# Relative-position attention with an fp4 feed-forward layer: the stages after the attention moved into the next block's turns

## The chip, the cores and the metric

The kernel runs on one core of a Trainium2 chip. The metric is the device time of one execution in microseconds (us). Before the change three runs gave a median of 1003.06 us (1002.17 to 1003.11). One further execution was taken with the hardware profiler; all rows below are of that one.

Engines: PE is TensorE (PEld its weight loads), DVE is VectorE, ACT is ScalarE, POOL is GpSimd, SP is SyncE, which issues DMAs. Each runs its own program in order, and they wait for one another through semaphores.

## What is computed

The input x is 2048 tokens of 128 channels; attention has 16 heads of 8 channels. Cut to what matters, the reference is:

```python
term1 = einsum('bhqd,bhkd->bhqk', Q, K)
term2 = einsum('bhqd,kd->bhqk', Q, r)            # r: sinusoids of the distance
scores = (term1 + term3 + rel_shift(term2 + term4)) / sqrt(8)
attn = softmax(scores); out = einsum('bhqk,bhkd->bqhd', attn, V) @ Wo + bo
x = layernorm(x + out)
gate, y = fp4_linear(x, w_gate), fp4_linear(x, w_up)      # 128 -> 352
x = layernorm(x + fp4_linear(silu(gate) * y, w_down))     # 352 -> 128
```

`rel_shift` moves row q of the position scores by its distance and lets what runs over the end spill from the next row; one cell between both parts is zero-padded. `fp4_linear` rounds both operands to fp4 in blocks of 16: divide by the block's scale (its largest magnitude / 6), round to the grid 0, 0.5, 1, 1.5, 2, 3, 4, 6, multiply sign and scale back in.

## The kernel before, in words

**Head** (`program`, L154). x is projected, keys and queries are turned by sinusoids, split into bfloat16 parts and written to DRAM, from where SP loads them as stacks for one head at a time (`load_stack`, L136).

**Turns** (`attention`, L377). The queries are cut into four blocks of 512 (`NQ`), and a unit is one head of one block: 64 units. One turn of the loop over units has nine places. In each of places 0 to 7 TensorE computes one half (1024 keys) of the scores of 128 queries, queries on partitions (`max_half`, L507); it goes into one of two PSUM slots of two banks, and VectorE reduces it to a row maximum (`max_half`, L692: L700 with the strip that masks the diagonal, L705 without). Place 8 is the extra block: the spilt scores nearest the diagonal (`max_extra`, L533, with the mask product at L547), in a slot as well; VectorE reduces it (L711) and then takes the negated maximum of all (`neg`, L715). GpSimd splits that into two bfloat16 parts (`shift`, L762), TensorE transposes them in place 3 of the next turn (`turn_shift`, L551), ScalarE copies them (`copy_shift`, L649), SP puts them into the query stack as two more rows, and so the second computation of the scores, keys on partitions, comes out with the maximum already subtracted. That one is done in 17 pieces of 128 keys by 512 queries (`scores`, L559, two pieces a place, from place 6 of the next turn on, `pieces_by` at L433), each in one of three PSUM banks (`piece`, L391). ScalarE takes the exponential (`exps`, L642, L647) into one of ten buffers `et`. GpSimd sets the cells around the diagonal of four or five pieces and of the seventeenth to zero (`mask`, L773: L780, L783, L788, L790). TensorE multiplies by the values (`values`, L588, L601) four pieces later (`values_by`, L450) into one bank for four heads; ScalarE copies that bank to `o_raw` after four units (`take_values`, L656, L659).

The order in each engine is the one that the loops over units and places write out. A bank of the ring of three is free for TensorE again when ScalarE has finished with the item three back (`piece_taken`).

**After the turns** the feed-forward weights are quantized by VectorE and GpSimd (`Fp4`, L99) and transposed.

**Tail** (`finish`, L826). `o_raw` of all heads is transposed (L951), the denominators are finished, and then four blocks of 512 tokens pass through the stages in the hand-written order `ORDER` (L920): mean over values (`attend`), its transpose and the output product (L967, L977), first layer norm, fp4 of x (L117 to L133, with the signed scales from GpSimd), its transpose (L986), gate and up products (L996), Silu on ScalarE (L1044), the product `hid` (L1225), magnitudes and signs (L1053, L1054), fp4 of two tiles of `hid` at a time, transposes (L1007), the down product (L1017), second layer norm, store. One block's stage stands between those of its neighbours, so that the engines overlap.

Of the kernel before, what the change touches and what calls it, by code (L numbers as in the profile page):

```python
# [14 lines left out]
DK = C // H  # L15
# [24 lines left out]
ETS = 10  # L40
SLOTS = 2
# [4 lines left out]
def constants():  # L46
# [23 lines left out]
    masks = np.stack([np.eye(128), np.where((c <= low + 1) & (c < 32), NEG, 0)], 1).astype(bf)  # L70
# [15 lines left out]
W_COLS = 2 * 3 * 128 + INNER  # L86

# [9 lines left out]


class Fp4:  # L99

    def __init__(self, sb, name, width):
        nb = width // BLK
        self.top = sb(name + "_top", [128, nb], F32)
        self.scl = sb(name + "_scl", [128, nb], F32)
        self.inv = sb(name + "_inv", [128, nb], F32)  # L110
        self.a = sb(name + "_a", [128, width], F32)
        self.low = sb(name + "_low", [128, width], F32)
        self.high = sb(name + "_high", [128, width], F32)
        self.ss = sb(name + "_ss", [128, width], F32)

    def dve(self, dve, link, dst, mag, scaled, signed, signed_count, ready):
        link(dve.tensor_reduce(self.top[:], blocks(mag), AX.X, ALU.max))  # L117
        dve.tensor_scalar(self.scl[:], self.top[:], 1.0 / 6.0, 1e-12, ALU.mult, ALU.max).then_inc(scaled[0], 1)
        dve.wait_ge(*scaled)
        link(dve.reciprocal(self.inv[:], self.scl[:]))  # L120
        link(dve.tensor_scalar(self.inv[:], self.inv[:], TIE_DOWN, None, ALU.mult))  # L121
        link(dve.tensor_tensor(blocks(self.a[:]), blocks(mag), wide(self.inv[:], BLK), ALU.mult))  # L122
        link(dve.tensor_scalar(self.low[:], self.a[:], 1.0, HALF_GRID, ALU.min, ALU.add))  # L123
        link(dve.tensor_scalar(self.a[:], self.a[:], 1.0, None, ALU.max))
        link(dve.scalar_tensor_tensor(self.high[:], self.a[:], MIDS_C, self.a[:], ALU.mult, ALU.subtract))  # L125
        link(dve.scalar_tensor_tensor(self.high[:], self.a[:], MIDS_C, self.high[:], ALU.mult, ALU.subtract))  # L126
        link(dve.scalar_tensor_tensor(self.a[:], self.low[:], HALF_GRID + 1, self.high[:], ALU.subtract, ALU.add))  # L127
        dve.wait_ge(signed, signed_count)
        dve.tensor_tensor(dst, self.a[:], self.ss[:], ALU.mult).then_inc(ready, 1)  # L129

    def pool(self, pool, sgn, scaled, scaled_count, signed):
        pool.wait_ge(scaled, scaled_count)
        pool.tensor_tensor(blocks(self.ss[:]), blocks(sgn), wide(self.scl[:], BLK), ALU.mult).then_inc(signed, 1)  # L133
# [20 lines left out]
def program(nc, a, out):  # L154
# [3 lines left out]
    with ExitStack() as ctx:  # L158
# [8 lines left out]
        masks = sb("masks_sb", [128, 2, 128], BF16)  # L167
        eye32 = sb("eye32", [128, 128], F32)
        nat = sb("nat", [128, T, 4 * C], F32)
# [4 lines left out]
        borow = sb("borow", [128, C], F32)  # L174
        wguT = sb("wguT", [128, 2, 384], F32)
        wdT = sb("wdT", [128, 3, 128], F32)

        o_raw = sb("o_raw", [128, NQ, H, 128], F32)

        early = o_raw[:].rearrange("p q h c -> p (q h c)")  # L180
        zprod = early[:, 0:S].rearrange("p (t c) -> p t c", c=C)
        xT = early[:, S:2 * S + 1]
        until_finish = ctx.enter_context(ExitStack())
        qst = sb("qst", [128, STACKS, 2, QB], BF16, until_finish)
        kst = sb("kst", [128, STACKS, 2, S], BF16, until_finish)
        w1 = sb("w1", [128, 2 * C], F32, until_finish)
        w2 = sb("w2", [128, 2 * C], F32, until_finish)
        urow = sb("urow", [128, C], F32, until_finish)

        strip = sb("strip", [128, 2048], F32, until_finish)  # L190
# [21 lines left out]
        with ExitStack() as pre:  # L212
# [9 lines left out]
            term = early[:, 5 * 1024:6 * 1024].rearrange("p (n c) -> p n c", n=2)  # L222
            res = early[:, 6 * 1024:6 * 1024 + 1536].rearrange("p (n c) -> p n c", n=3)
            prt = sbp("prt", [128, 3, 3, S + 1], BF16)

            with nc.Block() as block:
# [38 lines left out]
                def _(pe):  # L265
                    def by_token(t):

                        if t >= 2:
                            pe.wait_ge(nat_taken, t - 1)
                        pe.matmul(banks[:, 6 + t % 2, 0:256], xT[:, 128 * t:128 * t + 128], w1[:],  # L270
                                  start=True, stop=True)
                        pe.matmul(banks[:, 6 + t % 2, 256:512], xT[:, 128 * t + 1:128 * t + 129], w2[:],
                                  start=True, stop=True).then_inc(nat_done, 1)
# [19 lines left out]
                def _(act):  # L293
# [15 lines left out]
                    def by_token(t):  # L309
                        act.wait_ge(nat_done, t + 1)  # L310
                        act.copy(nat[:, t, :], banks[:, 6 + t % 2, :]).then_inc(nat_taken, 1)
# [61 lines left out]
        attention(nc, ctx, a, out, banks, masks, eye32, nat, mx, nshift, xb, part_k, part_q, xb_in, borow, wguT, wdT,  # L373
# [3 lines left out]
def attention(nc, ctx, a, out, banks, masks, eye32, nat, mx, nshift, xb, part_k, part_q, xb_in, borow, wguT, wdT,  # L377
# [33 lines left out]
    z_done = sem("z_done")  # L411
    w_pad = sem("w_pad")
    w_in = sem("w_in")
    w_mag_done = sem("w_mag_done")
    w_sgn_done = sem("w_sgn_done")
    w_scaled = sem("w_scaled")
    w_signed = sem("w_signed")
# [852 lines left out]
```

## Time and profile before

| what | value |
|---|---|
| median of three runs | 1003.06 us |
| the profiled execution's own time | 1001.47 us |
| its span, first to last instruction | 999.7 us |
| TensorE busy | 847.4 us, 85% of the span |
| VectorE busy | 810.9 us, 81% |
| ScalarE busy | 740.2 us, 74% |
| GpSimd busy | 289.5 us, 29% |
| mean granted TensorE clock | 0.918 |

The shares are averages over a head, the 64 turns, a drain and the tail, in which different engines are at their limit; the rows by stage tell more. Matmuls are pipelined and their records overlap, so a sum of their durations is more than the time that they take; what one costs is read from the distance of starts. The granted clock is given as a share of 2.4 GHz.

### The profile page before, as it was taken

The numbers are of one execution on the slowest core, as the hardware profiler recorded it, in microseconds if no ns is written. First come the engines' busy times: TensorE is split into PE (matmuls) and PEld (weight loads), VectorE is DVE, ScalarE is ACT, GpSimd is POOL, SyncE is SP. The second block draws the span as 40 slices with busy tenths as digits, with TensorE's granted clock in tenths as the row PEclk, the third lists the DMA queues.
The fourth block names the chain that finished last, engine by engine and source line by source line (L and its number), as shares of the span: only waits on it lengthen the run. The fifth ranks groups of instructions, "written<-read, shape, count | busy, mean of one in ns | idle before, by whom it ended". The sixth has DMA issues, their size and how long they took to land. (4 is left out here: it accounts for less than half of the span.)

```text
span 999.7 us, 50105 instructions
## 1 busy us (share of the span) xinstructions
PE 847.4 (85%) x21425; PEld 636.6 (64%) x21425; DVE 810.9 (81%) x1225; ACT 740.2 (74%) x1374; POOL 289.5 (29%) x1002
## 2 busy tenths in 40 slices
PE   4759999999999999999999999999999973453252
PEld 2416777777777777777777777777777753242242
DVE  4358989889898889898888988898988935689784
ACT  4517989889898989898888989898989852332321
POOL 3362233322232322223233323223322241112211
PEclk9758999999999999999999999999999987675775
DMA  9731112221122211122211122222122000000000
GB/s 241 214 94 50 53 51 58 58 60 54 52 54 56 63 56 55 52 56 58 61 54 53 52 56 61 57 57 53 52 55 63 13 6 0 1 0 0 12 10 21
DMA packets 38970, 54.23 MB, mean 54 GB/s; under 512 B 8921, under 2 KB 30361, under 8 KB 38553
## 3 DMA queue, kind: packets, MB, share of 16 engines
q1 hardware_dynamic: 35840, 48.86, 17.6%
q8 instruction: 172, 2.82, 1.2%
q10 hardware_dynamic: 2912, 2.19, 0.9%
q14 instruction: 46, 0.37, 0.1%
HBM read 44.98 MB, written 5.77 MB: 51 GB/s over the span
## 5 line engine op out<-in xcount | busy, mean ns | idle before, releaser
L647 ACT ACTIVATE et<-banks 128x512 f32<-128x512 f32 x1088 | 645.5, 599 | 79.2 <-PE banks L575 30.4
L575 PE MATMUL banks<-qst,kst 98*32 98x512 bf16 (+3 forms) x4864 | 423.0, 347 | 0.3 <-DMA qst<-shT 0.3
L700 DVE CUSTOM_DVE_ANT_0 masked_scores<-banks,strip 128x1024 bf16<-128x1024 f32 x272 | 333.1, 1225 | 58.0 <-PE banks L528 37.2
L601 PE MATMUL banks<-et,vst 128*32 128x128 f32 x8704 | 349.5, 272 | 7.8 <-ACT o_raw L659 5.5
L705 DVE TENSOR_REDUCE mx<-banks 128x1 f32<-128x1024 f32 x240 | 293.9, 1225 | 34.6 <-PE banks L522 15.3
L601 PEld LDWEIGHTS banks<-et,vst 128*32 128x32 f32 x8704 | 260.6, 109 | 66.9 <-ACT et L647 15.2
L522 PE MATMUL banks<-kst,qst 96*32 96x512 bf16 (+13 forms) x2560 | 189.6, 341 | 13.2 <-DMA qst<-parts_q 7.2
L528 PE MATMUL banks<-kst,qst 96*32 96x512 bf16 (+11 forms) x2496 | 193.5, 348 | 2.4 <-DVE mx L711 2.0
L575 PEld LDWEIGHTS banks<-qst,kst 98*32 98x32 bf16 x4864 | 161.1, 96 | 34.2 <-ACT et L647 2.6
L522 PEld LDWEIGHTS banks<-kst,qst 96*32 96x32 bf16 x2560 | 78.1, 97 | 53.5 <-issue 30.7
L528 PEld LDWEIGHTS banks<-kst,qst 96*32 96x32 bf16 x2496 | 79.0, 98 | 35.8 <-DVE mx L705 3.3
L788 POOL TENSOR_TENSOR et<-zeros 128x4 f32<-128x4 f32 x64 | 13.0, 204 | 237.6 <-ACT et L647 237.6
L783 POOL TENSOR_SCALAR_AFFINE_SELECT et<-et 128x128 f32<-128x128 f32 x256 | 72.7, 284 | 0.0
L780 POOL TENSOR_TENSOR et<-zeros 1x1 f32<-1x1 f32 x240 | 47.5, 198 | 45.1 <-ACT et L647 41.4
L1007 PE MATMUL banks<-eye,hq 128*128 128x128 f32 (+1 forms) x48 | 12.3, 384 | 56.9 <-DVE hq L129 51.7
L780 POOL TENSOR_TENSOR spare<-zeros 1x1 f32<-1x1 f32 x64 | 11.8, 185 | 142.1 <-ACT et L647 142.1
L1084 ACT COPY hqT<-banks 128x256 f32<-128x256 f32 x16 | 6.0, 372 | 55.0 <-PE banks L1007 55.0
L1007 PEld LDWEIGHTS banks<-eye,hq 128*128 128x128 f32 (+1 forms) x48 | 6.5, 178 | 62.6 <-DVE hq L129 54.5
L790 POOL TENSOR_SCALAR_AFFINE_SELECT et<-et 128x508 f32<-128x508 f32 x64 | 42.6, 666 | 0.0
L765 POOL CAST nhl<-neg 128x4 bf16<-128x4 f32 x64 | 11.9, 185 | 86.6 <-DVE neg L715 86.2
L1114 POOL TENSOR_SCALAR var<-var 128x4 f32<-128x4 f32 x8 | 1.8, 224 | 101.4 <-ACT square L1061 101.4
L986 PE MATMUL banks<-eye,xq 128*128 128x128 f32 x16 | 4.5, 435 | 28.4 <-DVE xq L129 28.4
(141 smaller groups left out, 745.5 us busy)
## 6 DMA issues: line engine op xcount, KB each, us to landing
kst<-parts_k SPq DMA_DIRECT2D x128, 96.0 KB
kst<-parts_k SPq DMA_DIRECT2D x128, 64.0 KB
qst<-parts_q SPq DMA_DIRECT2D x128, 48.0 KB
kst<-parts_k SPq DMA_DIRECT2D x128, 32.0 KB
qst<-parts_q SPq DMA_DIRECT2D x128, 32.0 KB
parts_q<-prt SPq DMA_DIRECT2D x21, 128.0 KB, 4.7
turn_sb<-turn SPq DMA_DIRECT2D x8, 256.0 KB, 8.0
qst<-parts_q SPq DMA_DIRECT2D x128, 16.0 KB
```

Source lines behind the costliest of these rows:

```text
L522: ins = pe.matmul(o[rows, 0:cut[g]], qst[0:SCORE_ROWS, r, 0, q], kst[0:SCORE_ROWS, r, 0, j0:j0 + cut[g]], start=True, stop=(cut[g] == 512) ...
L528: ins = pe.matmul(o[rows, cut[g]:512], qst[0:SCORE_ROWS, r, 1, q], kst[0:SCORE_ROWS, r, 1, j0 + cut[g]:j0 + 512], start=(cut[g] == 0), sto ...
L575: ins = pe.matmul(o[32 * g:32 * g + 32, cols], kst[0:STACK_ROWS, r, v, j], qst[0:STACK_ROWS, r, v, cols], start=(cols.start == 0), stop=(c ...
L601: ins = pe.matmul(pv_bank[32 * x:32 * x + 32, out_cols], vst[:, u % 3, jb, :], et[:, g, 128 * x:128 * x + 128], start=(p == 0), stop=(p == T),
L647: act.activation(et[:, n % ETS, :], piece(m), ACT.Exp, scale=SCALE).then_inc(piece_taken, 1)
L700: dve.tensor_tensor_reduce(out=masked_scores[:, e % SLOTS, :], in0=slot(e), in1=strip[:, at:at + 1024], scale=1.0, scalar=-3.0e38, op0=ALU ...
L705: dve.tensor_reduce(dst, slot(e), AX.X, ALU.max).then_inc(slot_taken[e % SLOTS], 1)
L780: pool.tensor_tensor(cell, zeros[0:1, 0:1], zeros[0:1, 0:1], ALU.add).then_inc(masked, 1)
L783: pool.affine_select(tile, tile, [[1, 128]], ALU.is_ge, 0.0, base=0, channel_multiplier=-1) \
L788: pool.tensor_tensor(four[:, :, 127:128].rearrange("p n c -> p (n c)"), zeros[:], zeros[:], ALU.add).then_inc(masked, 1)
L790: pool.affine_select(four[:, :, 0:127], four[:, :, 0:127], [[0, TILES], [-1, 127]], ALU.is_ge, 0.0, base=-2, channel_multiplier=1).then_in ...
L1007: ins = pe.transpose(banks[0:w, 6, 128 * c:128 * c + 128], hq[:, n % 2, INNER * i + r0:INNER * i + r0 + w], eye32[:])
```

## The change

The tail of blocks 0 to 2 moves into the turns of the next block. `PLACES` gives each stage its place, counted from the first place of the next block (nine to a turn, 144 to a block; negative ones lie in the block itself); `AT` sorts them into the loops, and every engine runs them there. All stages that need a PSUM bank (`BANK_STAGES`) take one of the ring of three, in the order written in `ring`, and ScalarE copies each bank to SBUF. Elementwise work of these stages goes to GpSimd, in fp4 steps of two or so instructions; VectorE keeps the block scales, reciprocals and layer-norm statistics (`bn_stats`). Silu becomes gate x (1 + tanh(gate / 2)) / 2. The weights are quantized by GpSimd and transposed in the turns of block 0. The last block's stages follow the turns in the order `LAST`, elementwise work on VectorE. The diagonal of the 16 key pieces is masked by TensorE products that add -1e30 to the scores; GpSimd masks the seventeenth only. The extra block takes a bank of the ring instead of a slot; ScalarE copies it to SBUF, and VectorE reduces it from there. The lag of the value products goes from 4 pieces to 6. In the head, queries and keys by token are copied apart from the values, two copies for one.

The diff, cut to its core (`finish`, `Fp4` and the old order go; the bodies of the stages are those of the tail unless shown):

```diff
+LAG = 6
+    first = np.where((p < 32) & (((p == 0) & (c == 0)) | ((c >= 1) & (c <= p))), NEG, 0)
+    masks = np.stack([np.eye(128), np.where((c <= low + 1) & (c < 32), NEG, 0), np.where(p < 32, first, np.where(c < p, NEG, 0))],
+                     1).astype(bf)
...
+    PLACES = {("values", 0): -88, ("values", 1): -52, ("values", 2): -16, ("shifts", 0): 0, ("ez", 0): 1,
+              ("next", 0): 2, ("next", 2): 3, ("values", 3): 21, ("den", 0): 22, ("rden", 0): 24, ("mean", 0): 25,
+              ("mean", 2): 26, ("mean_T", 0): 30, ("wo", 0): 32, ("sum1", 0): 33, ("sum1", 2): 34,
+              ("stats1", 0): 37, ("stats1", 1): 38, ("stats1", 2): 39, ("stats1", 3): 40, ("rstd1", 0): 41,
+              ("norm1", 0): 42, ("norm1", 2): 43, ("x_parts", 0): 47, ("x_scale", 0): 49}
+    PLACES.update({("xq", y, k): 50 + 2 * k for y in (0,) for k in range(5)})
+    PLACES.update({("xq", 2, k): 60 + 2 * k for k in range(5)})
+    PLACES[("xq_T", 0)] = 73
+    PLACES.update({("gate", y): 75 + 2 * y for y in range(TILES)})
+    PLACES.update({("up", y): 76 + 2 * y for y in range(TILES)})
+    PLACES.update({("hid", y): 78 + 2 * y for y in range(TILES)})
+    PLACES.update({("h_parts", 0): 84, ("h_scale", 0): 86, ("h_parts", 2): 90, ("h_scale", 2): 92})
+    PLACES.update({("hq", y, k): 87 + 9 * y + 2 * k - (k == 4) for y in range(TILES) for k in range(5)})
+    PLACES.update({("hq_T", y): 99 + 9 * y for y in range(TILES)})
+    PLACES.update({("down", y): 101 + 9 * y for y in range(TILES)})
+    PLACES.update({("sum2", y): 102 + 9 * y for y in range(TILES)})
+    PLACES.update({("stats2", y): 106 + 9 * y for y in range(TILES)})
+    PLACES.update({("rstd2", 0): 134, ("norm2", 0): 135, ("norm2", 2): 136})
+    W_PLACES = {("w_scale", 0): 18, ("w_T", 0): 90, ("w_T", 1): 92, ("w_T", 2): 94}
+    W_PLACES.update({("w_quant", y, k): 24 + 12 * y + 2 * k for y in range(4) for k in range(5)})
...
     def values_by(n):
-        due = n - 4
+        due = n - LAG
...
+        def quantize(eng, dst, m, s, width, side, first, ready, count, total, steps):
+            if 0 in steps:
+                link(eng, eng.tensor_tensor(blocks(a_), blocks(m), wide(inv[:, side, blk], BLK), ALU.mult))
+                eng.tensor_scalar(low, a_, 1.0, HALF_GRID, ALU.min, ALU.add)
+            if 1 in steps:
+                eng.tensor_scalar(c_, a_, 1.0, MIDS_C, ALU.max, ALU.mult)
+                link(eng, eng.tensor_scalar(a_, a_, 1.0, None, ALU.max))
+            if 2 in steps:
+                link(eng, eng.tensor_tensor(a_, c_, a_, ALU.subtract))
+                link(eng, eng.tensor_tensor(a_, c_, a_, ALU.subtract))
+            if 3 in steps:
+                link(eng, eng.tensor_scalar(low, low, HALF_GRID + 1, None, ALU.subtract))
+                link(eng, eng.tensor_tensor(a_, a_, low, ALU.add))
+            if 4 in steps:
+                link(eng, eng.tensor_tensor(blocks(c_), blocks(s), wide(scl[:, side, blk], BLK), ALU.mult))
+                eng.tensor_tensor(dst, a_, c_, ALU.mult).then_inc(ready, count)
...
                 def max_extra(u):
-                    e = half_use(u, EXTRA)
-                    take_slot(e)
+                    m = ring["extra", u]
+                    if m >= 3:
+                        pe.wait_ge(piece_taken, m - 2)
+                    o = piece(m)
...
+                        if i0 < 128 * p + 128 <= i0 + QB:
+                            lead = 1 if cut > 0 else 0
+                            for g in range(4):
+                                rows = slice(32 * g, 32 * g + 32)
+                                k0, k1 = (1 - lead, 32) if g == 0 else (0, 32 * g + 32)
+                                at = cut - 1 if g == 0 else cut
+                                ins = pe.matmul(o[rows, at + k0:at + k1], m_ahead[:, rows], eye[:, k0:k1],
+                                                start=False, stop=True, skip_group_check=True)
+                        elif 128 * p == i0 + QB:
+                            ins = pe.matmul(o[0:32, QB - 1:QB], m_ahead[:, 0:32], eye[:, 0:1],
+                                            start=False, stop=True, skip_group_check=True)
...
                     pe.wait_ge(piece_taken, ring["score", n] + 1)
-                    pe.wait_ge(masked, masked_by(n))
+                    if p == T:
+                        pe.wait_ge(masked, u + 1)
...
+                        if u < UNITS and i == EXTRA:
+                            max_extra(u)
+                        for key, b in AT.get((u, i), []):
+                            stage(key, b)
                         if scored < due:
                             scores(scored)
...
+                def copy_extra(u):
+                    m = ring["extra", u]
+                    act.wait_ge(piece_ready, m + 1)
+                    if u >= 2:
+                        act.wait_ge(neg_done, u - 1)
+                    act.copy(extra[:, u % 2, :], piece(m)[:, 0:128]).then_inc(piece_taken, 1)
...
+                    elif name == "gate":
+                        if b > 0 or y >= 2:
+                            act.wait_ge(hid_done, TILES * b + y - 1)
+                        act.activation(tanh[:, y % 2, :], o[:, 0:INNER], ACT.Tanh, scale=0.5)
+                        act.copy(gate[:, y % 2, :], o[:, 0:INNER]).then_inc(piece_taken, 1)
...
+                    dve.wait_ge(piece_taken, ring["extra", u] + 1)
+                    dve.tensor_reduce(mx[:, u % H, tiles, 2], extra[:, u % 2, :].rearrange("p (n c) -> p n c", n=TILES),
+                                      AX.X, ALU.max).then_inc(extra_done, 1)
...
+                def scales(m, width, side, ready):
+                    link(dve, dve.tensor_reduce(top[:, side, blk], blocks(m), AX.X, ALU.max))
+                    link(dve, dve.tensor_scalar(scl[:, side, blk], top[:, side, blk], 1.0 / 6.0, 1e-12,
+                                                ALU.mult, ALU.max))
+                    link(dve, dve.reciprocal(inv[:, side, blk], scl[:, side, blk]))
+                    dve.tensor_scalar(inv[:, side, blk], inv[:, side, blk], TIE_DOWN, None, ALU.mult) \
+                        .then_inc(ready, 1)
```

## Rows read from the trace of the kernel before

**Rows 1.** The page, busy tenths of TensorE and its granted clock in 40 slices.

```profile
PE   4759999999999999999999999999999973453252
PEclk9758999999999999999999999999999987675775
```

**Rows 2.** Windows: length, then busy us (count) of PE, PEld, DVE, ACT, POOL; PEclk, DMA, GB/s.

```profile
73.00:795.80 722.80, 712.40 (x20452) 545.35 (x20452) 642.57 (x899) 643.39 (x1137) 213.14 (x918) 0.99 0.20 54
795.80:821.60 25.80, 18.25 (x438) 12.17 (x438) 10.88 (x12) 16.65 (x35) 10.69 (x24) 0.95 0.01 3
821.60:999.70 178.10, 74.89 (x336) 56.70 (x336) 124.86 (x271) 52.12 (x154) 31.61 (x33) 0.66 0.02 7
```

**Rows 3.** One line's instructions (L715): ns min/median/max, first and last start.

```profile
L715 DVE TENSOR_REDUCE neg<-mx x64: 169/170/172, 73.0 to 795.8; 128x4 f32<-128x16 f32 x64
```

**Rows 4.** Waits from 100 to 780 us: us in total, times, longest.

```profile
PEld banks L522 <- issue: 20.5, 59, 0.5
...
PE banks L601 <- ACT o_raw L659: 5.5, 15, 0.4
```

**Rows 5.** Timeline of the drain: a one-cell mask of GpSimd, the last copy of `o_raw`.

```profile
803.00 1.24 POOL L780 TENSOR_TENSOR et<-zeros 1x1 f32<-1x1 f32 x1
...
815.59 0.59 ACT L659 COPY o_raw<-banks 128x512 f32<-128x512 f32 x1 [1.56 <-PE banks L601]
```

**Rows 6.** Timeline before the first turn: a long GpSimd product beside VectorE's maxima.

```profile
61.57 4.52 POOL L797 TENSOR_TENSOR o_raw<-nat 128x2048 f32<-128x2048 f32 x1
...
62.62 1.23 DVE L700 CUSTOM_DVE_ANT_0 masked_scores<-banks,strip 128x1024 bf16<-128x1024 f32 x1
```

**Rows 7.** Groups by form, ScalarE: count, busy us, mean ns, idle before.

```profile
L647 ACT ACTIVATE et<-banks 128x512 f32<-128x512 f32 x1088 | 645.5, 599 | 79.2 <-PE banks L575 30.4
...
L1044 ACT ACTIVATE gate<-banks 128x352 f32<-128x352 f32 x16 | 7.0, 455 | 17.0 <-PE banks L996 16.8
...
L1053 ACT ACTIVATE h_mag<-hid 128x704 f32<-128x704 f32 x8 | 6.3, 789 | 0.6 <-DVE hid L1225 0.6
...
L1044 ACT ACT_TABLE_LOAD x1 | 1.3, 1283 | 0.0
```

**Rows 8.** Timeline of TensorE around one extra block: start, us, what.

```profile
403.66 0.27 PE L542 MATMUL banks<-kst,qst 96*32 96x32 bf16 x15
...
403.76 0.23 PE L547 MATMUL banks<-masks_sb 128*32 128x128 bf16 x3
...
403.81 0.42 PE L575 MATMUL banks<-qst,kst 98*32 98x128 bf16 x8
```

**Rows 9.** Timeline of TensorE in the tail, f32 products at full clock.

```profile
893.05 1.06 PE L977 MATMUL banks<-wo,attT 128*128 128x128 f32 x8
893.95 2.53 PE L996 MATMUL banks<-wguT,xqT 128*128 128x352 f32 x8
```

**Rows 10.** Groups by form, VectorE's fp4 steps over 704 columns.

```profile
L121 DVE TENSOR_SCALAR h_fp_inv<-h_fp_inv 128x44 f32<-128x44 f32 x8 | 8.8, 1096 | 0.3
...
L122 DVE TENSOR_TENSOR h_fp_a<-h_mag,h_fp_inv 128x704 f32<-128x704 f32 x8 | 7.1, 892 | 0.3
...
L117 DVE TENSOR_REDUCE h_fp_top<-h_mag 128x44 f32<-128x704 f32 x8 | 7.0, 880 | 6.0 <-ACT h_sgn L1054 6.0
...
L123 DVE TENSOR_SCALAR h_fp_low<-h_fp_a 128x704 f32<-128x704 f32 x8 | 4.2, 527 | 0.3
```

**Rows 11.** The same view, GpSimd.

```profile
L790 POOL TENSOR_SCALAR_AFFINE_SELECT et<-et 128x508 f32<-128x508 f32 x64 | 42.6, 666 | 0.0
...
L133 POOL TENSOR_TENSOR h_fp_ss<-h_sgn,h_fp_scl 128x704 f32<-128x704 f32 x8 | 11.1, 1386 | 28.6 <-DVE h_fp_scl L118 28.6
```

**Rows 12.** Timeline of the tail: `att` and `xqT` of the first block, the last `hq`.

```profile
834.54 0.69 DVE L1169 TENSOR_TENSOR att<-zv,rden 128x512 f32<-128x512 f32 x1
...
854.10 0.59 ACT L1077 COPY xqT<-banks 128x512 f32<-128x512 f32 x1 [7.93 <-PE banks L986]
...
984.60 0.89 DVE L129 TENSOR_TENSOR hq<-h_fp_a,h_fp_ss 128x704 f32<-128x704 f32 x1
```

More of the change, by code:

```diff
@@ L86 @@
 W_COLS = 2 * 3 * 128 + INNER
+PAIR = 2 * INNER
 def blocks(ap):
@@ new lines, in attention @@
+    AT = {}
+    for b in range(NQ):
+        for name, place in PLACES.items():
+            if b < NQ - 1 or place < 0:
+                AT.setdefault(divmod((EXTRA + 1) * H * (b + 1) + place, EXTRA + 1), []).append((name, b))
+    for name, place in W_PLACES.items():
+        AT.setdefault(divmod(place, EXTRA + 1), []).append((name, 0))
+    order = ["shifts", "ez", "next", "values", "den", "rden", "mean", "mean_T", "wo", "sum1", "stats1", "rstd1",
+             "norm1", "x_parts", "x_scale", "xq_T"]
@@ new lines, in attention, with shifting @@
+    BANK_STAGES = ("values", "mean_T", "wo", "xq_T", "gate", "up", "hq_T", "down", "w_T")
+    ring = {}
+    def shifting(u, i):
+        return (0 < u < UNITS and i == SHIFT_AT) or (u == UNITS and i == 0)
+    for u in range(UNITS + 2):
+        for i in range(EXTRA + 1):
+            if shifting(u, i):
+                ring["shift", u - 1] = len(ring)
+            if u < UNITS and i == EXTRA:
+                ring["extra", u] = len(ring)
+            for key, b in AT.get((u, i), []):
+                if key[0] in BANK_STAGES:
+                    ring[key, b] = len(ring)
+            for n in range(pieces_by(u, i - 1) if i else pieces_by(u - 1, EXTRA), pieces_by(u, i)):
+                ring["score", n] = len(ring)
@@ new lines, in attention @@
+        y1 = shared[:, 1536:2048]
+        x1 = sb("x1", [128, TILES * C], F32, att)
+        xq = sb("xq", [128, TILES * C], F32, att)
+        xqT = sb("xqT", [128, TILES * C], F32, att)
+        y2 = sb("y2", [128, TILES * C], F32, att)
+        yo = sb("yo", [128, TILES * C], F32, att)
+        top = sb("top", [128, 2, 72], F32, att)
+        scl = sb("scl", [128, 2, 72], F32, att)
+        inv = sb("inv", [128, 2, 72], F32, att)
+        six = sb("six", [128, 6], F32, att)
+        stats = [sb(f"stats{n}", [128, TILES, 2], F32, att) for n in range(2)]
@@ new lines, in attention @@
+        rstd = [sb(f"rstd{n}", [128, TILES], F32, att) for n in range(2)]
+        q_a = sb("q_a", [128, PAIR], F32, att)
+        q_low = sb("q_low", [128, PAIR], F32, att)
+        q_c = sb("q_c", [128, PAIR], F32, att)
+        mag = sb("mag", [128, 2, PAIR], F32, att)
+        sgn = early[:, 0:2 * PAIR].rearrange("p (n c) -> p n c", n=2)
+        hid = early[:, 2 * PAIR:4 * PAIR]
+        hq = early[:, 4 * PAIR:5 * PAIR]
+        tanh = sb("tanh", [128, 2, INNER], F32, att)
+        gate = sb("gate", [128, 2, INNER], F32, att)
```

901 lines of the change are left out of this document (381 added, 520 removed).

## The prediction, made before the changed kernel ran

> **What bounds the kernel now.** I read the page's slices first. TensorE is full from the fourth slice to the thirty-second, at nine tenths or more of its clock from the fifth, and never again [rows 1]. So there are two kernels in one: turns, then a tail. The table by stage puts numbers to it: from 73.0 to 795.8 us TensorE is busy 712.4 of 722.8 us, with VectorE and ScalarE at 89% (642.6 and 643.4) and GpSimd at 29%; in the last 178.1 us TensorE has 74.9 and VectorE 124.9 us, and the clock is at 0.66 [rows 2]. The reductions that end each turn (`neg`) fall 64 times between 73.0 and 795.8 [rows 3]: a turn takes 722.8 / 63 = 11.47 us, a ninth of it (a place) 1.27. The list of waits shows what TensorE still loses there: its first weight load of a turn stands idle 20.5 us over 59 turns, 0.35 each, because `max_extra` holds one of the two slots until VectorE has read it; a further 5.5 us go to ScalarE's copies of `o_raw` [rows 4]. The last of these copies ends at 815.59 + 0.59 = 816.2 [rows 5]. That divides the span: head 73.0, turns 722.8, drain 20.4, tail 183.5.
>
> The change thus moves three quarters of the tail from a stretch where engines wait for one another into one where TensorE has no room and two others have a ninth.
>
> **The turn itself.** Removed: the 0.35 us, as the extra scores go to one of the three banks and ScalarE frees it. VectorE then waits for ScalarE's copy, but `max_extra` is issued at the start of place 8 and VectorE first has half 7 to reduce (1.23 [rows 6]), which covers the copy (at most a 128-column share of 0.60 [rows 7]). Without that cover the old wait comes back: bound 0 to 0.35, I take 0.35. Added: masks on TensorE for four pieces of 17, four products each, and one of a single column. The nearest row is the extra block's own: its four 128-column masks start at 403.76 and the next scores at 403.81, 0.05 us [rows 8]. With the weight loads I take 0.06 x 4 + 0.03 = 0.27; bounds 0.20 and 0.45. So a turn goes to 11.39, over 63 turns **-5 us**. GpSimd's masks leave, all but one per turn; they hid behind the lag of the value products, which grows from four to six pieces, so their going gives nothing in the turns.
>
> **Later stages in the turns, one block.** TensorE issues 36 transposes, 4 output products, 12 down products and 8 gate and up products. An f32 product is two records: eight of 128 columns took 1.06 us at full clock, eight of 352 columns 2.53 [rows 9], 0.13 and 0.32 each, the last one's end included. (36 + 8 + 24) x 0.13 + 16 x 0.32 = **14.0 us**, all on the path, since TensorE is the bound.
>
> Each of the 23 stages goes from 32-wide tiles to full-width ones and back. No row has that in a full stream. Nothing is one bound; the other is that what overlaps today is exposed: the masks' records last 0.23 us though the next begin 0.05 later, so some 0.17 each way [rows 8]. The prices above already hold one last record per stage, so I take 0.07 a stage, **1.6 us**. The Trainium skill's page TensorEngine Tiling (Array Packing), section Key Properties, says that changing the tiling mode drains the TensorE. By that rule the upper bound holds; it is a rival below.
>
> ScalarE gets about 16 us a block: 512 columns cost 0.60, 352 columns 0.46, 704 columns 0.79 [rows 7]. Four tanh with a copy each and four up copies are 5.5; `x_parts` and two `h_parts` 4.4; nine copies of transposed and product banks some 6. Spread out this is 1.0 a turn beside 643.4 / 64 = 10.1, plus 0.25 for the extra copy: 11.4, no more than TensorE's. A gate and an up place together cost ScalarE about 3.7 and TensorE 3.8, so neither adds to the other. But `h_parts` are 1.57 us in one go, and TensorE is ahead by three banks only. I let it cross 0.3 of each burst: 0.9 + 2 x 1.3 = **3.5 us**.
>
> VectorE gets some 11 us. The h scale is a reduction of 0.88, two short steps (0.6 by my estimate) and a multiply that took 1.10 for 44 elements beside a GpSimd product [rows 10], 2.6 us in one go, twice; the x scale by its width 2.0; eight statistics at about 0.45. TensorE can be one half ahead, so I take 1.0 off each burst, and off the four statistics that stand in neighbouring places: 2 x 1.6 + 1.0 + 0.8 = **5.0 us**.
>
> GpSimd takes the elementwise work. A two-input step over 352 columns costs half of 1.39, 0.7 to 0.8, and a one-input step at the pace of the 508-column select (0.67) about 0.5 [rows 11]. An fp4 tile of ten steps is 6.8 us against nine places, 11.4; a block some 60 us against 16 turns, 182. It fits, with two to three places between each last step and the TensorE stage that wants it. Does it slow VectorE's maxima? A 2048-column GpSimd product lasted 4.52 us beside maxima that kept their 1.23 [rows 6]. So I cost it at nothing but the round trip GpSimd to ScalarE for `ez`, **0.5 us**. If that cover goes, `turn_shift` is what is late next, as `shift` stands behind these steps in GpSimd's queue.
>
> Sum: 14.0 + 1.6 + 3.5 + 5.0 + 0.5 = 24.6, say 25 a block, **+75 us** for three. Block 0 carries three early value transposes, the weights' transposes and their 2.3 us scale: **+5**. On SP three stores and the `wo` load join; a store waits for `norm2` at place 136, behind it stands `shift(u+1)`, and its data are there a turn earlier: nothing.
>
> **Drain.** Today VectorE quantizes the weights here, and GpSimd's one-cell masks take 1.24 instead of 0.2 us beside it [rows 5]; TensorE waits on them. Both are gone: 20.4 to about 18, **-2.4**.
>
> **The last block alone.** From the copy of `o_raw` to `att`: transposes, denominators, two products, about 3.4 (estimate). From `att` (835.2) to the end of the `xqT` copy (854.7) the first block of before took 19.5 [rows 12]; ten fp4 steps instead of seven add 1: 20.5. Then VectorE carries all: four `hid` of three steps (1.2 each), two scales (1.8 without GpSimd beside them), two fp4 passes of six two-input steps at 0.89 and four one-input steps at 0.53 (7.5 [rows 10]): 23.4, with about 6 for the first gate and two waits for `h_parts`: 29.5. From the last `hq` (985.5) to the end took 14.2 [rows 12]; by single tiles 2.4 less: 11.8. Together 65 (bounds 59 to 76) against 183.5: **-118.5**.
>
> **Sum.** 999.7 - 5 + 75 + 5 - 2.4 - 118.5 = 953.8 us of span. The profiled execution's own time is 1.8 over its span, the median 1.6 over that: **957 us**.
>
> **Rivals.**
> 1. Bursts hide: the slots and banks absorb what I let cross, and only TensorE's 14.0 stays. 957 - 3 x 11 = 924. For it: VectorE and ScalarE have a tenth free. Against: they have it only on average.
> 2. The wait moves: VectorE, now with the stages' work, still holds each turn's first half, and the 0.35 stays: 957 + 22 = 979.
> 3. Every tile-width switch drains: 23 x 3 x (0.34 - 0.07) = 19 more, 976. Against: the one transpose in today's turns, 8 wide, stands before no wait of that kind in the list [rows 4]. It is what the Trainium skill's rule on tiling modes (TensorEngine Tiling (Array Packing), Key Properties) would make of this change.
> 4. Tanh and Exp do not share a table: eight loads a block at 1.28 us [rows 7] on a ScalarE that is nearly full, 24 x 1.28 = 31, 988. The Trainium skill's page ScalarE: Activation LUTs, section Table sets: the hidden batching unit, puts both in one set; no run here shows it.
> 5. Slower: engines in order take turns instead of overlapping. Each stage passes TensorE, ScalarE and VectorE by the same ring of three banks; if every stage holds up the others, a block costs 14 + 16 + 11 = 41 and more, not 25: 957 + 50 = 1007. It decides from 25 + 46 / 3 = 40 us a block. Against it: the stages sit places apart, and most of them use another engine's free tenth.
>
> **How the numbers follow.** Forecast 0.55, rival 1 0.14, rival 2 0.11, rival 3 0.06, rival 4 0.03, rival 5 0.11. The forecast's own range, with tail and masks at their bounds, is 935 to 980. The range reaches from rival 1, with the tail's lower bound, past rival 4: 915 to 998. A measurement of this kernel tells 0.2% (2 us) from no change. Faster is all but rival 5 and a little of rival 4: 0.88; same 0.02; slower 0.10.
>
> **What would show it.** `neg` last at about 871 us, then 18 and 65. Turns of block 0 at 11.4 to 11.7, of the others at 12.9 on average, longest where gates stand (place 75 on) and where the scales do. No idle before the first weight load of a turn. TensorE over 98% in the turns; GpSimd near 45%; VectorE's maxima at 1.23. One table load. I am wrong if the turns show a new repeated wait of TensorE (on `xq_done`, `hq_done`, `shift_done`, or a bank), if the first 16 turns are slower than 11.8, or if the tail is over 76.

## The result, and the profile after

The changed kernel takes 961.97 us (median of four runs, 960.17 to 962.35) against 1002.71 us for the kernel before beside it: ratio 0.9589, 95% interval 0.9577 to 0.9601. Its profiled execution took 962.23 us over a span of 960.5 us, 39.2 us less than the span of 999.7 before.

The page, busy tenths of TensorE and its granted clock in 40 slices, to be laid beside [rows 1]:

```profile
PE   4667999999999999999999999999999999999233
PEclk9767999999999999999999999999999999999665
```

TensorE is now full up to the 37th slice, not the 32nd, and three slices are left of the stretch in which it has little to do. The same three stages as in [rows 2], in the same columns, and the reductions that end the turns, as in [rows 3]:

```profile
73.70:875.20 801.50, 778.75 (x21741) 637.63 (x21741) 667.44 (x990) 688.05 (x1321) 370.81 (x646) 0.99 0.18 50
875.20:892.80 17.60, 15.95 (x477) 11.31 (x477) 0.12 (x1) 15.18 (x33) 2.16 (x6) 1.00 0.07 18
892.80:960.50 67.70, 20.87 (x72) 15.18 (x72) 40.06 (x86) 13.96 (x35) 4.21 (x7) 0.60 0.01 4
```

```profile
L1002 DVE TENSOR_REDUCE neg<-mx x64: 169/170/172, 73.7 to 875.2; 128x4 f32<-128x16 f32 x64
```

The turns grew from 722.8 to 801.5 us, the drain went from 20.4 to 17.6 and the tail from 183.5 to 67.7: +78.7, -2.8 and -115.8, with 0.7 more in the head, make the -39.2. The trade is the one that was forecast. VectorE and ScalarE took in work (667.4 and 688.1 us), but in longer turns their shares fell, from 89% to 83 and 86%; TensorE is at 97.2%.

A turn is not one length any more. By the starts of the 64 reductions, in the blocks after the first it runs from 10.8 to 17.2 us (turns of a block are counted from 0 to 15 below; the windows are of the third block). One window a turn, in the same columns (turn 7, without stages; turn 5, with the x scale; turn 8, with `xq_T`, three gate and three up stages; turns 9 and 10, with the fp4 scales of `hid`):

```profile
545.38:556.71 11.33, 11.33 (x352) 10.85 (x345) 10.27 (x14) 10.30 (x21) 6.71 (x13) 1.00 0.20 58
520.16:532.81 12.65, 11.69 (x350) 8.73 (x345) 11.38 (x18) 11.09 (x22) 5.95 (x11) 1.00 0.18 55
556.71:573.90 17.19, 16.91 (x350) 9.82 (x343) 10.29 (x15) 12.86 (x29) 6.08 (x11) 1.00 0.21 52
573.90:589.48 15.58, 15.21 (x397) 10.26 (x393) 11.61 (x18) 14.15 (x28) 8.58 (x14) 1.00 0.11 33
589.48:602.95 13.47, 11.64 (x323) 8.38 (x312) 11.62 (x19) 10.95 (x22) 11.81 (x16) 1.00 0.13 35
```

The plain turn has no idle TensorE, and takes 11.32 us as the rule; before, its like took 11.28. In the gate turn (17.19) TensorE is busy nearly to the end too. In the last of these turns it stands idle for 1.8 us. The last two have to be read together: `neg` is VectorE's instruction, the scales before it make it late, and TensorE is then already in the next turn (397 records in the one, 323 in the other).

The waits from 100 to 860 us (total, times, longest), to be laid beside [rows 4]:

```profile
PEld banks L785 <- ACT et L880: 16.4, 15, 1.4
...
PE banks L785 <- ACT o_raw L899: 11.0, 15, 1.1
...
PEld banks L691 <- issue: 1.3, 3, 0.5
```

The row of 20.5 us ahead of the turn's first weight load is down to 1.3, as forecast, and yet the plain turn is no shorter. The row of 5.5 us on the copies of `o_raw` has doubled. No wait of TensorE on a step of GpSimd is in the list. The page gives GpSimd 43%, VectorE's maxima take 1.22 us (1.23 before), and there is one table load:

```profile
L285 ACT ACT_TABLE_LOAD x1 | 1.3, 1283 | 7.4 <-issue 7.4
```

### The profile page after: what moved, and what is told of

It reads as the page before. It is cut to its first block, busy times and chain, and to the rows that moved or that the text cites. A ratio compares the mean times of both kernels' runs of the same rounds, so it can differ in the third digit from the quotient of the medians.

```text
span 960.5 us, 51108 instructions
## 1 busy us (share of the span) xinstructions
PE 858.6 (89%) x22497; PEld 686.8 (72%) x22497; DVE 740.4 (77%) x1120; ACT 746.3 (78%) x1452; POOL 411.3 (43%) x686
## 4 chain that ended last, share of the span: by engine, by line
PE 72%; DVE 13%; ACT 5%; issue 4%; DMA 3%; POOL 2%; SPq 1%; POOLq 0%; DVEq 0%; ACTq 0%
PE banks L785 22%; PE banks L746 20%; PE banks L697 10%; PE banks L691 10%; DVE masked_scores L987 3%; DVE mx L992 3%; ACT et L880 2%; PE banks L792 2%; PE banks L823 2%; DMA turn_sb<-turn 2%; PE banks L833 1%; PE banks L766 1%; DVE top L1008 1%; PE banks L756 1%; ACT o_raw L899 1%
## 5 line engine op out<-in xcount | busy, mean ns | idle before, releaser
L746 PE MATMUL banks<-qst,kst 98*32 98x384 bf16 (+3 forms) x4864 | 455.7, 348 | 2.9 <-ACT et L880 2.9
L746 PEld LDWEIGHTS banks<-qst,kst 98*32 98x32 bf16 x4864 | 190.9, 96 | 46.8 <-ACT et L880 17.3
L697 PE MATMUL banks<-kst,qst 96*32 96x512 bf16 (+10 forms) x2496 | 206.1, 348 | 3.2 <-DVE mx L992 2.9
L1136 POOL TENSOR_SCALAR_AFFINE_SELECT et<-et 128x512 f32<-128x512 f32 x64 | 40.8, 637 | 285.9 <-ACT et L880 285.1
L691 PEld LDWEIGHTS banks<-kst,qst 96*32 96x32 bf16 x2560 | 93.1, 97 | 38.8 <-DVE mx L987 15.4
L697 PEld LDWEIGHTS banks<-kst,qst 96*32 96x32 bf16 x2496 | 93.7, 98 | 27.6 <-DVE mx L992 8.8
L756 PE MATMUL banks<-masks_sb 128*32 128x128 bf16 (+4 forms) x1024 | 71.7, 201 | 0.0
L1123 POOL CAST nhl<-neg 128x4 bf16<-128x4 f32 x64 | 11.9, 186 | 89.4 <-DVE neg L1002 88.3
L756 PEld LDWEIGHTS banks<-masks_sb 128*32 128x32 bf16 x1024 | 41.4, 96 | 2.2 <-issue 0.3
L1097 POOL TENSOR_SCALAR rstd<-stats 128x4 f32<-128x4 f32 x8 | 1.9, 232 | 67.7 <-DVE stats L1024 67.6
L766 PEld LDWEIGHTS banks<-qst,kst 98*32 98x32 bf16 x1024 | 27.3, 96 | 4.3
L766 PE MATMUL banks<-qst,kst 98*32 98x128 bf16 x1024 | 29.9, 219 | 0.0
L823 PE MATMUL banks<-wguT,xqT 128*128 128x352 f32 x64 | 28.0, 542 | 1.2 <-ACT xqT L924 0.7
L576 POOL TENSOR_SCALAR q_low<-q_a 128x352 f32<-128x352 f32 (+2 forms) x22 | 28.0, 1271 | 1.9
```

The source lines that it names most:

```text
L691: ins = pe.matmul(o[rows, 0:cut[g]], qst[0:SCORE_ROWS, r, 0, q], kst[0:SCORE_ROWS, r, 0, j0:j0 + cut[g]], start=True, stop=(cut[g] == 512) ...
L697: ins = pe.matmul(o[rows, cut[g]:512], qst[0:SCORE_ROWS, r, 1, q], kst[0:SCORE_ROWS, r, 1, j0 + cut[g]:j0 + 512], start=(cut[g] == 0), sto ...
L746: ins = pe.matmul(o[32 * g:32 * g + 32, cols], kst[0:STACK_ROWS, r, v, j], qst[0:STACK_ROWS, r, v, cols], start=(cols.start == 0), stop=(c ...
L756: ins = pe.matmul(o[rows, at + k0:at + k1], m_ahead[:, rows], eye[:, k0:k1], start=False, stop=True, skip_group_check=True)
L766: ins = pe.matmul(o[32 * g:32 * g + 32, q], kst[0:STACK_ROWS, r, 1, j:j + 32], qst[0:STACK_ROWS, r, 1, q], start=(y == 0), stop=(y == TILE ...
L823: pe.matmul(o[:, 0:INNER], xqT[:, cols(y, 1, C)], wguT[:, int(name == "up"), 0:INNER], start=True, stop=True).then_inc(piece_ready, 1)
```

## The experiments

Each is the changed kernel with one edit, in 8 to 10 on top of the edit of experiment 3; the edits are shown by their core, and `...` marks what is left out. The kernel before ran beside them at 1003.27, 1002.94 or 1003.5 us. Experiment 2 leaves work out, 4, 5 and 6 do extra work that no result needs; the others compute the same as the changed kernel.

**1. The extra block back in a slot** (`max_extra` behind half 7, VectorE reads PSUM; no copy by ScalarE).

```diff
-                    m = ring["extra", u]
-                    if m >= 3:
-                        pe.wait_ge(piece_taken, m - 2)
-                    o = piece(m)
+                    e = half_use(u, EXTRA)
+                    take_slot(e)
+                    o = slot(e)
...
```

> The extra block goes back into a slot and VectorE reduces it from PSUM; the rest is the changed kernel. If the change gave back the 0.35 us wait per turn, the plain turn goes from 11.32 to about 11.6 us, the list of waits shows the first weight load of the turns idle again some 0.3 us a turn, and the time rises by 15 to 22 us, to 977 to 984. If the wait was worth little (rival: something else holds the turn at 11.3), plain turns stay within 0.1 us and the time within 5 us of 962.

Measured: 966.82 us (965.7 to 967.58), ratio 0.9642 (0.9624 to 0.9661), 4.9 us over the changed kernel; a plain turn 11.38. Of its waits from 100 to 780 us:

```profile
PEld banks L689 <- issue: 13.0, 35, 0.8
```

The row is back, and it costs 0.06 to 0.08 us a turn. Why so little is to be seen in the kernel before, at the extra block of [rows 8] (timeline; idle time before in brackets):

```profile
404.39 0.15 PEld L522 LDWEIGHTS banks<-kst,qst 96*32 96x32 bf16 x8 [0.44 <-issue]
404.42 0.45 PE L522 MATMUL banks<-kst,qst 96*32 96x512 bf16 x8 [0.19 <-DVE mx L700]
```

The queue of weight loads, which starts ahead of the products, was idle for 0.44 us here while TensorE itself was idle for 0.19. The prediction read the queue that runs ahead. The products' own row stands in the same list as [rows 4], over the same window:

```profile
PE banks L522 <- DVE mx L700: 2.2, 12, 0.2
```

That is 2.2 us beside 20.5. The 4.9 us are the price of the whole move, ScalarE's copy included.

**2. TensorE's masks of the 16 pieces left out.**

```diff
-                        if i0 < 128 * p + 128 <= i0 + QB:
+                        if False:
...
-                        elif 128 * p == i0 + QB:
+                        elif False:
```

> The products that mask the diagonal of the 16 key pieces are left out (these cells then keep their unmasked scores). The plain turn of the changed kernel is 11.32 us; the one before was 11.28 with 0.35 of wait, so the masks should cost 0.39 a turn and not the 0.27 of the forecast: plain turn 10.93, time 25 us lower, about 937. By the forecast's price: 11.05 and 17 us, 945. If another engine holds the turn from there on (ScalarE, VectorE at 10.8), between both.

Measured: 953.41 us (953.07 to 954.88), ratio 0.9514 (0.9492 to 0.9535), 8.6 us less; a plain turn 11.17. The masks cost 0.15 us a turn, below the lower bound of 0.20, and both expectations were too high. With experiment 1 the plain turn adds up: 11.28 before, less 0.06 to 0.08, plus 0.15, is 11.35 to 11.37, and 11.32 was measured.

**3. The bank of values copied two exponentials earlier.**

```diff
-                            late = scored - LAG - 2
+                            late = scored - LAG
```

> ScalarE copies the value bank two exponentials earlier. Every fourth turn is 12.88 us instead of 11.32 in block 0, 1.56 more; before it was 0.76 more. If TensorE stands because ScalarE's copy is late in ScalarE's order, the fourth turns fall to 11.7 to 12.2 us and the time by 8 to 18 us, to 944 to 954. If it stands because the last value products themselves are late, the copy only waits longer in its new place and the time stays within 3 us.

Measured: 949.4 us (948.21 to 949.85), ratio 0.9467 (0.945 to 0.9485), 12.6 us less than the changed kernel. Turns with the copy in block 0 go from 12.88 to 12.17 (0.85 over a plain turn, near the 0.76 of the kernel before), and two rows of its waits are

```profile
PEld banks L785 <- issue: 4.6, 15, 0.4
...
PE banks L785 <- ACT o_raw L899: 0.3, 2, 0.2
```

The turns as a whole shrink by as much, from 801.4 to 790.4 us. So the 11.0 us above were the copy's place in ScalarE's program. With the lag of the value products at six pieces the copy was written behind eight, and ScalarE did two exponentials of 0.6 us first, while the value products of the next group stood at the head of TensorE's queue, waiting for the bank.

**4. One more tile-width switch a turn**: a 128x128 transpose into unused columns of the extra block's bank.

```diff
+                    pe.transpose(o[:, 384:512], eye32[:], eye32[:]).then_inc(piece_ready, 1)
```

> One more 128x128 f32 transpose in every turn, into columns of the extra block's bank that nothing reads. Its own stream is 0.11 us: if a full-width product among 32-wide ones costs only that, 64 x 0.11 = 7 us more, about 969. If each change of tile width drains TensorE (the trace of the changed kernel shows about 0.15 us before and 0.15 to 0.2 after a stage), 64 x 0.4 = 26 us more, about 988, and the plain turn goes to 11.7.

Measured: 985.81 us (984.4 to 986.85), ratio 0.9832 (0.9812 to 0.9851), 23.8 us more; a plain turn 11.71, 0.39 longer. The transpose is the middle line of this timeline of TensorE:

```profile
205.27 0.22 PE L718 MATMUL banks<-masks_sb 128*32 128x128 bf16 x1
205.42 0.33 PE L720 MATMUL banks<-eye 128*128 128x128 f32 x1
205.68 0.40 PE L746 MATMUL banks<-qst,kst 98*32 98x512 bf16 x4
```

Full-width records of 128 columns that follow one another start 0.11 us apart in the trace. Here 0.15 pass before the full-width one starts and 0.26 before the 32-wide ones go on, so of the 0.39 a turn 0.11 are its own stream and 0.28 the two changes of tile width. The change of type, f32 among bf16, is not the price: the 32-wide products of the values are f32 too, and in this trace one of them starts at 205.06, 0.01 us ahead of a bf16 product of the extra block. Of the changed kernel's turns, the one with seven stages (17.19) gives the same price: 5.87 us over a plain turn, of which 4 records at 0.11 and 12 at 0.30 (2.53 us for eight less the last one's 0.45, over seven [rows 9]) are 4.0, and 1.9 are left for seven entries: 0.27 each. One of its gate stages, two records, and what follows:

```profile
563.33 0.86 PE L823 MATMUL banks<-wguT,xqT 128*128 128x352 f32 x2
564.12 0.40 PE L746 MATMUL banks<-qst,kst 98*32 98x512 bf16 x4
```

0.79 us from start to start, where the two records' stream is 0.59. This is what the Trainium skill's page TensorEngine Tiling (Array Packing), section Key Properties, says of a change of the tiling mode, that it drains the TensorE; the trace agrees that a change costs time, 0.28 us for the way in and out. The first weight load of the full-width stage starts only with its product here (205.41 and 205.42), so the runs do not tell whether the time goes to a drain or to a weight load that can't run ahead.

**5. VectorE's scales of x and `hid` computed twice** in the turns' blocks and the last.

```diff
                     blk = slice(0, width // BLK)
+                    if width != W_COLS and ready is not None:
+                        scales(m, width, side, None)
...
```

> VectorE works out the fp4 scales of x and of the hidden tiles twice in a row (four instructions again, some 1.9 us for a hidden pair, 1.5 for x). In the last block's tail this is on the path anyway: 5 us. By the forecast a burst beyond 1.0 us crosses to TensorE in full, so three blocks add 3 x 5.3 = 16 us: 21 in all, 983. If the slots hide the bursts (rival 1): 5 us in all, 967.

Measured: 993.96 us (989.46 to 997.1), ratio 0.9898 (0.9863 to 0.9932). A block takes 218.5 us against 208.0, for 5.5 us of added VectorE work: twice as much is lost. Of the 10.5 us, TensorE is idle for 4.7 and busy for 5.7 more with the same products, as its granted clock fell. Turn 10 of the third block, which took 13.47 us at a clock of 1.00 above, is here

```profile
602.91:621.81 18.90, 15.74 (x322) 10.33 (x312) 14.28 (x23) 10.14 (x20) 13.81 (x17) 0.73 0.11 29
```

Its waits:

```profile
PE banks L691 <- DVE mx L987: 13.2, 8, 3.1
...
ACT et L880 <- PE banks L766: 12.0, 3, 4.0
```

TensorE stands up to 3.1 us before a half's slot, and ScalarE up to 4.0 us for the pieces that it then lacks.

**6. ScalarE's magnitudes and signs computed twice**, the second time into a tile that nobody reads.

```diff
                         act.activation(sgn[:, y // 2, :], hid[:, h], ACT.Sign).then_inc(h_parts, 1)
+                        again(hid[:, h], PAIR)
...
```

> ScalarE takes magnitudes and signs of x and of the hidden pairs once more, into a tile that nothing reads (1.57 us each for a pair, 1.25 for x, 4.4 a block). By the forecast what is beyond 0.3 us of a burst crosses in full: three blocks add 13 us, the tail up to 4: about 978. If TensorE's stages leave ScalarE room (rival 1): within 5 us of 962.

Measured: 978.12 us (976.45 to 978.57), ratio 0.9752 (0.9733 to 0.977). A block takes 213.5 us, 5.5 more for 4.3 us of added work (0.62 twice for x, 0.77 four times). TensorE is idle for 3.3 us more a block and busy for 2.2 more, with a granted clock of 0.89 in turn 10 of the third block. So most of the added work crosses here too, and the clock adds to it.

**7. All fp4 steps of a tile in the place of the first.**

```diff
-    PLACES.update({("hq", y, k): 87 + 9 * y + 2 * k - (k == 4) for y in range(TILES) for k in range(5)})
+    PLACES.update({("hq", y, k): 87 + 9 * y for y in range(TILES) for k in range(5)})
```

(the same for both `xq`)

> The five fp4 steps of a tile stand in GpSimd's queue at one place instead of every second one. A hidden tile is some 10 us of GpSimd in one go, and the split of the maxima (shift) stands behind it: if that matters, turn_shift waits 3 to 6 us in the turns with a hidden tile, four a block, and the time rises by 30 to 60 us. If GpSimd has the room and the lag hides it, within 3 us of 962.

Measured: 1041.43 us (1038.31 to 1042.99), ratio 1.0382 (1.0356 to 1.0408): slower than the kernel before. Turns 10 to 13 of a block take 18 to 19.8 us instead of 13. Of the 27.6 us more a block, 15.8 are idle time of TensorE and 11.8 longer busy time, at granted clocks of 0.82 to 0.91 in these turns. Its waits:

```profile
ACT shT L887 <- PE banks L727: 49.4, 24, 4.2
PEld banks L727 <- POOL nhl L1125: 46.6, 16, 3.9
PE banks L727 <- POOL nhl L1125: 42.1, 16, 3.7
```

L727 is `turn_shift`, and L1125 one of the three instructions of `shift`, which in GpSimd's program stand behind the steps. The steps are longer than thought. GpSimd's groups in the changed kernel:

```profile
L576 POOL TENSOR_SCALAR q_low<-q_a 128x352 f32<-128x352 f32 x15 | 21.0, 1402 | 1.3
...
L579 POOL TENSOR_SCALAR q_a<-q_a 128x352 f32<-128x352 f32 x15 | 16.3, 1087 | 0.0
...
L582 POOL TENSOR_TENSOR q_a<-q_c,q_a 128x352 f32<-128x352 f32 x15 | 14.1, 937 | 1.2
...
L626 POOL TENSOR_SCALAR tanh<-tanh 128x352 f32<-128x352 f32 x12 | 5.8, 483 | 0.0
```

The ten instructions of a tile come to 10.3 us, against the 6.8 that were estimated.

**8. Stages in pairs** (on experiment 3): each up product directly behind its gate product, three of the four down products behind the next tile's transposes.

```diff
-    PLACES.update({("up", y): 76 + 2 * y for y in range(TILES)})
+    PLACES.update({("up", y): 75 + 2 * y for y in range(TILES)})
...
-    PLACES.update({("down", y): 101 + 9 * y for y in range(TILES)})
+    PLACES.update({("down", y): 108 + 9 * y - 7 * (y == 3) for y in range(TILES)})
...
```

> Base: the changed kernel with the bank of values copied two exponentials earlier (949.4 us, 0.9467 of before). Here each up product also goes directly behind its gate product (same place) and three of four down products directly behind the next tile's transposes, so TensorE enters full-width tiles 16 times a block in place of 23. My theory (0.28 us of drain for each entry, measured with one added transpose a turn): 7 x 0.28 x 3 = 5.9 us less, 943.5, ratio 0.941. Rival, the drain counts by record and not by entry, or hides in these turns: 949 to 950, ratio 0.946 to 0.947. Second rival, ScalarE's tanh and two copies in one go (1.4 us) hold a bank back and cost more than the entries give: above 950.

Measured: 944.33 us (943.64 to 946.6), ratio 0.9413 (0.9396 to 0.943), 0.0054 below that of experiment 3; the intervals do not overlap, and 0.941 was forecast for a loss per entry. By the traces TensorE enters full-width tiles 15 times a block, in place of 22 (one of the 23 stages directly follows another already). A gate and its up product, four records, now take 1.38 us from their start to that of the next score:

```profile
551.41 1.45 PE L823 MATMUL banks<-wguT,xqT 128*128 128x352 f32 x4
552.79 0.40 PE L746 MATMUL banks<-qst,kst 98*32 98x384 bf16 x8
```

Apart, they took 0.79 each. This is the fastest version of this study. The gain is not evenly spread: turn 8, with the most gate stages, grew from 17.2 to 17.6 and turn 14 from 13.5 to 14.7, and others lost up to 1.5 us (turn 9 from 15.6 to 14.5, turn 11 from 13.4 to 11.9).

**9. ScalarE's signs four to six places behind the magnitudes** (on experiment 3).

```diff
-    PLACES.update({("h_parts", 0): 84, ("h_scale", 0): 86, ("h_parts", 2): 90, ("h_scale", 2): 92})
+    PLACES.update({("x_signs", 0): 53, ("h_parts", 0): 84, ("h_scale", 0): 86, ("h_signs", 0): 89,
+                   ("h_parts", 2): 91, ("h_scale", 2): 93, ("h_signs", 2): 96})
...
```

> Same base (949.4 us, 0.9467). ScalarE's magnitudes and signs are no longer taken in one go: the signs (0.60, 0.79 and 0.79 us a block) come 4 to 6 places behind the magnitudes, and the block scales wait for the magnitudes alone. The same work in all. If ScalarE's work crosses into the turn because a burst of it is longer than three banks cover: up to 2.2 us a block less, 943 to 946, ratio 0.940 to 0.943. If it crosses because ScalarE has no free time in these turns at all, the place does not matter: 948.5 to 950.5, ratio 0.946 to 0.948.

Measured: 948.16 us (947.04 to 948.3), ratio 0.9445 (0.943 to 0.9459). The interval overlaps that of experiment 3 (0.945 to 0.9485) and the blocks are equal (204.9 us for 204.8). The time moved within the block: turn 5 went from 12.8 to 12.2 and turn 9 from 15.6 to 15.2, turn 10 from 12.1 to 13.1. So over a block the length of ScalarE's burst is not what costs. That ScalarE's total in these turns does cost would fit, but turn 9 holds both engines' bursts, and which of them bounds it is not told apart.

**10. The masks back on GpSimd** (on experiment 3): a select, and a one-cell product, for each piece on the diagonal.

```diff
-                            if scored % PIECES == T:
-                                mask(scored // PIECES)
+                            mask(scored)
...
-                    if p == T:
-                        pe.wait_ge(masked, u + 1)
+                    pe.wait_ge(masked, masked_by(n))
...
```

> Same base (949.4 us, 0.9467), with the masks of the 16 pieces on GpSimd as in the kernel before (a select and a one-cell product for the four pieces on the diagonal) in place of the products on TensorE. If GpSimd's short steps leave room within the lag of six pieces (7.6 us less a step of at most 1.4 and the exponential): the turn loses the 0.15 us that TensorE's masks cost, 8.6 us in all, 941, ratio 0.938. If the values wait for masks behind GpSimd's fp4 steps: a new wait of TensorE on that select, in the turns with fp4 steps (about 9 of 16) at 1 us or more each, 27 us and more, above 965.

Measured: 961.89 us (960.16 to 963.22), ratio 0.9583 (0.9566 to 0.96): 12.5 us more than experiment 3, between the two theories. Plain turns do fall to 11.15 to 11.2, as without masks; the turns with fp4 steps lose more. Its waits:

```profile
POOL et L1159 <- ACT et L894: 65.2, 28, 5.8
...
POOL et L1155 <- ACT et L894: 38.3, 92, 1.6
...
PE banks L806 <- POOL early L603: 4.6, 5, 1.2
PEld banks L742 <- POOL nhl L1140: 4.5, 6, 1.4
```

The values hardly wait for a select (2.5 us, twice). GpSimd waits for exponentials ahead of the selects (L1159), up to 5.8 us at a time, and ahead of the one-cell products (L1155), with the fp4 steps behind in its program; its wait for the seventeenth piece is nothing new (253.1 us in experiment 3, 139.5 here). GpSimd also has 27 us more work a block: in turns 12 and 13 it is busy for 13.1 of 13.8 and 13.6 of 14.3 us, in experiment 3 for 12.2 and 8.9 of 12.9. Then `hq_T` (L806) and `turn_shift` (L742) wait for GpSimd. Which of the two costs more, its waits or its added work, is not told apart. The masks on TensorE cost 8.6 us of stream, and together they cost more than that on GpSimd.

## Why the prediction came out as it did

957 us was forecast and 962 measured, 5 us apart. That nearness is luck: four terms missed by more than that, the wait by 17 us and the copies by 11 one way, the three blocks by 15 and the masks by 8 the other. Each measured value is from the experiment named, or from the landmarks.

| term | predicted | measured |
|---|---|---|
| extra block's wait, 63 turns | -22 | -4.9 (1) |
| masks on TensorE | +17 | +8.6 (2) |
| copies of `o_raw`, in the turns | 0 | +11.0 (3) |
| three blocks' stages | +75 | +60 |
| block 0 | +5 | +4 |
| drain | -2.4 | -2.8 |
| tail | -118.5 | -115.8 |

The three blocks: a block takes 208.0 us on average against 183.9 before, 72.3 for three; less 48 of 63 turns' share of wait and masks (2.8) and what the copies took there (9.6, by experiment 3's 204.8 us), 60 are left.

- **The extra wait** is the step that failed most. The change removed the row, as forecast, but the row counted the weight-load queue, and taking it away won 0.08 us a turn, not 0.35 (1). In effect it was close to rival 2, whose mechanism (VectorE holding each turn's first half) did not come.
- **Masks**: the size was off, 0.15 us a turn for 0.27. That is 0.04 a piece, below even the 0.05 for a piece's four products that was read from [rows 8]; what hides the rest was not tried.
- **The copies of `o_raw`** were not in the working at all. The lag's growth from four pieces to six was treated as a cover for masks; that it also moves ScalarE's copy behind two more exponentials was missed. It took turns of block 0 over the 11.8 that was named as a sign of error (11.82 on average).
- **TensorE's stages, 14.0 us a block**: 68 records at 0.11 and 16 at 0.30 are 12.3; the estimate had counted each last record's end.
- **Tile-width switches, 1.6 us a block**: 22 x 0.28 = 6.2. The value of 0.07 taken near the lower bound was wrong, and rival 3's mechanism, a loss at every entry with an upper bound of 0.34, is the one that the runs bear out (4, 8); alone it would not have given 976, as other terms came out lower.
- **Bursts, 9.0 us a block with `ez`**: of 60 / 3 = 20 us a block, TensorE's 12.3 + 6.2 leave 1.5. Single turns show more (the four statistics 0.9, the x scale 1.4 over a plain turn), and others less: the last turn of a block takes 10.8, and the copies that cost 0.76 each before may add little to turns that are late anyhow. In the sum most of what was let cross comes back. That is no sign of room: most of what was added on top came back as idle time of TensorE (4.7 of 5.5 us in 5, 3.3 of 4.3 in 6), and a lower granted clock added 5.7 and 2.2 us a block. A balance of engines, more than a fraction of each burst, seems to set it; this was not taken apart further.
- **GpSimd at nothing**: right, with the cover named. The steps took half as long again as estimated, and fitted because they are spread; without the spreading `turn_shift` is late, TensorE's clock falls too, and the kernel is slower than before (7). Rival 5's sign was thus one edit of places away, by a different mechanism: not each stage passing three engines, but one engine's queue.
- **Tables**: one load, so rival 4 did not come.
- **Drain and tail**: 17.6 and 67.7 for 18 and 65. By the tail's parts: 4.1 to `att` for 3.4, 20.9 to the copy of `xqT` for 20.5, 31.6 to the last `hq` for 29.5, 11.1 to the end for 11.8.
- **TensorE over 98% in the turns**: 97.2%; the idle is in the turns with copies and scales.

The copies of the changed kernel were a loss of its own making and the tile-width switches one that pairing lessens: with both mended (8) the time is 944.3 us, 1.8% under the changed kernel and 5.9% under the one before.

## What to carry to other kernels

A wait is worth what the engine's products lose, not what the queue that runs ahead of them shows as idle: look at both rows at the same instant before a gain is booked. When work is moved into a stream of a full engine, count the entries into another tile width as well as the records, and put stages that need it next to each other. When a lag is lengthened, go through everything that is counted from it on every engine; and give a shared in-order queue short steps, and be sparing with what waits ahead of them. When work is added to measure what a wait is worth, read the granted clock beside the time: part of the loss can be the clock's.

## What the runs showed of the hardware

- Entering full-width tiles from a stream of 32-wide ones and leaving them cost TensorE 0.28 us at a granted clock of 1.00 (4), found again as 0.27 in the turn with seven stages.
- GpSimd's one-input instructions differ by what they compute: over 128x352 f32, minimum with addition took 1.40 us, a maximum 1.09, and addition with multiplication 0.48. Two-input products took 0.79 to 0.94.
- VectorE's short multiply after the reciprocal, 1.10 us for 44 elements in the kernel before [rows 10], took 0.32 on average here. In both traces it took 0.18 to 0.20 us when no GpSimd instruction ran (ten times), and 0.42 to 1.10 when one did (sixteen times); each of the sixteen ended 0.03 to 0.05 us after that GpSimd instruction.
- In turns in which TensorE stood idle for about 3 us its granted clock fell: 0.73 in turn 10 of the third block of experiment 5, 0.89 in that of experiment 6, 0.83 in a turn of 19.7 us of experiment 7, means between its two levels of 1.2 and 2.4 GHz; plain turns show 1.00.
